# Graph attention with gated update: row sums and neighbour counts turned once and spread through DRAM

**Profiler page.** One profiled execution on the slowest core, in us unless ns is written; L12 is line 12 of the kernel. 1 busy time (PEld: TensorE's weight loads), 2 busy tenths in 40 slices (PEclk: granted clock), 3 DMA queues, 4 the chain that ended last, 5 costly groups with the idle time before them and its releaser, 6 DMA issues. The chain is left out here.

```text
span 2077.8 us, 24065 instructions
## 1 busy us (share of the span) xinstructions
PE 1825.3 (88%) x8509; PEld 882.3 (42%) x8509; DVE 1668.7 (80%) x2474; ACT 1404.1 (68%) x2061; POOL 240.7 (12%) x174
## 2 busy tenths in 40 slices
PE   5579999899888998889997998989988999988995
PEld 3234454344443354433543445433544435443442
DVE  3688888888878887888888888789888888889923
ACT  2587668775777757777588766876677775877621
POOL 0000020120210111120201202012011102012012
PEclk8558999999999999999999999999999999999997
DMA  6411342213312333113320233212321133201000
GB/s 177 124 64 62 77 117 91 73 43 90 112 51 73 71 87 106 41 73 76 107 91 22 84 86 100 86 72 54 89 102 61 63 87 96 101 22 32 1 21 21
DMA packets 61437, 156.29 MB, mean 75 GB/s; under 512 B 11633, under 2 KB 23410, under 8 KB 61298
## 3 DMA queue, kind: packets, MB, share of 16 engines
q1 hardware_dynamic: 56834, 137.94, 23.2%
q0 software_dynamic: 4480, 16.78, 2.2%
HBM read 87.31 MB, written 17.04 MB: 50 GB/s over the span
## 5 line engine op out<-in xcount | busy, mean ns | idle before, releaser
L885 ACT ACTIVATE scores<-scores,negmax 128x1024 f32<-128x1024 f32 x512 | 585.9, 1145 | 276.9 <-DVE negmax L1182 275.8
L1182 DVE CUSTOM_DVE_ANT_0 scores<-SP,bias 128x1024 f32<-128x1024 f32 x512 | 615.8, 1222 | 149.3 <-PE SP L422 111.8
L1143 DVE TENSOR_TENSOR ground<-ground,edge 128x1024 f32<-128x1024 f32 x512 | 621.4, 1267 | 85.9 <-ACT ground L856 85.5
L856 ACT ACTIVATE ground<-SP 128x1024 f32<-128x1024 f32 x512 | 497.6, 1028 | 230.1 <-PE SP L527 227.2
L422 PE MATMUL SP<-kst,qst 96*128 96x512 f32 x1024 | 446.6, 531 | 128.7 <-DVE negmax L1182 116.3
L527 PE MATMUL SP<-qst,kst 97*128 97x512 f32 x1024 | 366.9, 467 | 15.7 <-ACT ground L856 15.3
L422 PEld LDWEIGHTS SP<-kst,qst 96*128 96x128 f32 x1024 | 193.4, 207 | 329.9 <-DVE negmax L1182 216.4
L551 PE MATMUL GB<-ground,vals 128*32 128x512 f32 x2048 | 283.1, 626 | 11.2 <-DVE ground L1143 11.2
L527 PEld LDWEIGHTS SP<-qst,kst 97*128 97x128 f32 x1024 | 175.3, 197 | 235.3 <-ACT ground L856 180.7
L613 PE MATMUL GB<-edge,turned 128*128 128x512 bf16 x512 | 128.0, 393 | 3.8 <-ACT turned L971 3.3
L1402 POOL TENSOR_SCALAR small<-mv 128x4 f32<-128x4 f32 x16 | 9.7, 607 | 909.1 <-DVE mv L1076 909.1
(11 more groups left out here) (127 smaller groups left out, 1999.0 us busy)
## 6 DMA issues: line engine op xcount, KB each, us to landing
adj_n<-in_adj SPq DMA_DIRECT2D x64, 512.0 KB, 3.7
kst<-adj_t SPq DMA_DIRECT2D x128, 128.0 KB, 2.4
turned<-in_adjT SPq DMA_DIRECT2D x32, 512.0 KB, 4.4
qst<-scores SPq DMA_DIRECT2D x96, 128.0 KB, 2.4
xT<-in_xT SPq DMA_DIRECT2D x8, 1024.0 KB, 7.8
kst<-x1c SPq DMA_DIRECT2D x64, 128.0 KB, 2.4
qst<-final SPq DMA_DIRECT2D x128, 64.0 KB, 2.0
adj_t<-in_adjT SPq DMA_DIRECT2D x16, 512.0 KB, 4.5
```

Of the source, the lines that this page charges most:

```text
L856: act.activation(probs[q % PSLOTS][:, 2 * hp:2 * hp + 2, :], SP[p % 2][:, :].rearrange("p (h n) -> p h n", h=2), ACT.Exp).then_inc(s["prob ...
L885: act.activation(scores[u % SLOTS][:, :], scores[u % SLOTS][:, :], ACT.Exp, scale=-1.0, bias=negmax[:, h, t:t + 1], accum_out=rowsum[:, h, ...
L1143: dve.tensor_tensor(tile, tile, bc(edge[:, t, j % NH * HALF:(j % NH + 1) * HALF], [P, 2, HALF]), ALU.min).then_inc(s["prob_masked"], 1)
L1182: dve.tensor_tensor_reduce(out=scores[u % SLOTS][:, :], in0=SP[ring(u) % 2][:, :], in1=bias[t % BIAS_SLOTS][:, :], scale=-1.0, scalar=-NEG ...
```

**Starting point.**

| | us |
|---|---|
| median of 3 runs | 2082.17 (2081.67 to 2082.32) |
| the profiled execution | 2079.33 |
| its span in the trace | 2077.8 |
| TensorE matmuls busy | 1825.3 (88%) |
| VectorE busy | 1668.7 (80%) |
| ScalarE busy | 1404.1 (68%) |
| GpSimd busy | 240.7 (12%) |

**Computes.**

```python
# layer 0, x: (8, 1024, 256), 8 heads of 32
scores = einsum('bnhd,bmhd->bhnm', q, k) * scale
attn = softmax(where(adj == 0, -inf, scores), axis=-1)
h = einsum('bhnm,bmhd->bnhd', attn, v).reshape(b, n, d)
y = h @ Wo + bo + x
x1 = layernorm(y) * gamma + beta
# layer 1
weight = mask / (sum(mask, axis=-1, keepdims=True) + 1e-8)
agg = einsum('dbmn,bnh->bmdh', weight, x1)
out = relu(agg @ Wd.T + bd)
r = sigmoid(out @ Wri.T + bri + x1 @ Wrh.T + brh)
z = sigmoid(out @ Wzi.T + bzi + x1 @ Wzh.T + bzh)
n = tanh(out @ Wni.T + bni + r * (x1 @ Wnh.T + bnh))
return layernorm((1 - z) * n + z * x1) * gamma1 + beta1
```

**Change tried.** The reciprocal row sums of all eight heads are transposed once per graph by TensorE, copied to SBUF by ScalarE, stored to DRAM, and read back four times, each time with one row broadcast to the 32 partitions of each head. The counts are handled likewise, with two broadcasts to all 128 partitions. The products with broadcast columns and the ScalarE copies of their results are gone. Bank 3, free of them, takes every second projection of the next graph's queries and keys; the count of edges, its reciprocal and the moves of the stacked keys and queries stand at other places of the order. In the diff below the parts of `phase_a` that were only moved into functions of their own are left out.

```diff
+        sums_dram = nc.dram_tensor("sums_scratch", (H * NT, P), F32, kind="Internal").ap()
+        counts_dram = nc.dram_tensor("counts_scratch", (NT, P), F32, kind="Internal").ap()
+        sums_rows = bias[3][0:H * NT, 0:2 * P].bitcast(F32)
+        counts_rows = bias[2][0:NT, 0:2 * P].bitcast(F32)
...
+                def save_turned(name, dram, rows):
+                    sp.wait_ge(s[f"{name}_sb"], up(f"{name}_sb", 1))
+                    sp.dma_start(dram, rows).then_inc(s[f"{name}_out"], 16)
+
+                def spread_sums(j):
+                    g, nh = j // NH, j % NH
+                    if j > 0:
+                        sp.wait_ge(s["att_sb"], up("att_sb", j))
+                    for h in range(GH):
+                        row = (g * GH + h) * NT + 4 * nh
+                        sp.dma_start(recb[h * HD:(h + 1) * HD, :], sums_dram[row:row + 4, :].rearrange("t n -> (t n)").partition_broadcast(HD)
+                                     ).then_inc(s["rec_in"], 16)
+
+                def spread_counts(mh):
+                    if mh == 1:
+                        sp.wait_ge(s["att_sb"], up("att_sb", QUARTERS))
+                    sp.dma_start(recip[:, mh * HALF:(mh + 1) * HALF], counts_dram[4 * mh:4 * mh + 4, :].rearrange("t n -> (t n)").partition_broadcast(P)
+                                 ).then_inc(s[f"recip_in{mh}"], 16)
...
+                    save_turned("sums", sums_dram, sums_rows)
+                    sp.wait_ge(s["sums_out"], up("sums_out", 16))
...
+                    spread_sums(0)
+                    save_turned("counts", counts_dram, counts_rows)
+                    sp.wait_ge(s["counts_out"], up("counts_out", 16))
+                    spread_counts(0)
+                    spread_sums(1)
+                    if more_to_come:
                         sp.wait_ge(s["st_ps"], up("st_ps", PAIRS // 2))
                         for k in range(2):
                             move_part(0, k)
-                        move_second()
+                    spread_sums(2)
+                    if more_to_come:
+                        sp.wait_ge(s["st_ps"], up("st_ps", 3 * PAIRS // 4))
+                        move_part(1, 0, slice(0, HALF))
+                    spread_sums(3)
+                    if more_to_come:
+                        sp.wait_ge(s["st_ps"], up("st_ps", PAIRS))
+                        move_part(1, 1)
+                        move_part(1, 0, slice(HALF, N))
+                    spread_counts(1)
...
-                    if update and i > 0:
-                        pe.wait_ge(s["lo_made"], up("lo_made", i))
-                    elif i > 1:
+                    if i == 1 and update:
+                        pe.wait_ge(s["counts_sb"], up("counts_sb", 1))
+                    if i > 1:
                         pe.wait_ge(s["lo_made"], up("lo_made", i - 1))
-                    bank = 2 if update else 2 + i % 2
+                    bank = 2 + i % 2
...
                         pe.wait_ge(s["att_sb"], up("att_sb", 3))
-                        pe.wait_ge(s["rec_sb"], up("rec_sb", 4))
-                    if i == 1 and prepare:
-                        pe.wait_ge(s["lo_made"], up("lo_made", 8))
+                        if prepare:
+                            pe.wait_ge(s["lo_made"], up("lo_made", 8))
+                        else:
+                            pe.wait_ge(s["counts_sb"], up("counts_sb", 1))
...
-                        if t == 4:
...
-                            for i in range(4):
-                                for h in range(GH):
-                                    last = pe.matmul(GB[3][h * HD:(h + 1) * HD, i * P:(i + 1) * P],
-                                                     rowsum[:, g * GH + h, nh * 4 + i:nh * 4 + i + 1].broadcast_to([P, HD]),
-                                                     ident[:, :], start=True, stop=True)
-                            last.then_inc(s["rec_ps"], 1)
-                        if q == 6:
...
+                    def turn_sums():
+                        pe.wait_ge(s["recsum_made"], up("recsum_made", 0))
+                        if before:
+                            pe.wait_ge(s["nh_sb"], up("nh_sb", 0))
+                        pe.transpose(GB[3][0:H * NT, 0:P], rowsum[:, :, :].rearrange("p h t -> p (h t)"), ident[:, :]).then_inc(s["sums_ps"], 1)
+
+                    def turn_counts():
+                        pe.wait_ge(s["recip_made"], up("recip_made", 1))
+                        pe.transpose(GB[3][0:NT, 0:P], counts[:, :], ident[:, :]).then_inc(s["counts_ps"], 1)
...
+                    def others(q):
+                        if q == 1:
+                            turn_sums()
+                        if q == 5:
+                            count_edges()
+                        if q == 8:
+                            turn_counts()
...
-                    if attend:
-                        if prepare:
-                            pe.wait_ge(s["vals_sb"], up("vals_sb", 3))
-                        pe.wait_ge(s["recip_made"], up("recip_made", 1))
-                        turn_counts(1, 0)
...
+                def copy_turned(name, rows):
+                    act.wait_ge(s[f"{name}_ps"], up(f"{name}_ps", 1))
+                    act.wait_ge(s["score_sb"], up("score_sb", 0))
+                    act.activation(rows, GB[3][0:rows.shape[0], 0:P], ACT.Copy).then_inc(s[f"{name}_sb"], 1)
...
-                            if t == 5:
...
-                                act.activation(recb[:, :], GB[3][:, :], ACT.Copy).then_inc(s["rec_sb"], 1)
-                            if q == 14:
-                                turned_counts(0)
+                            if q == 2:
+                                copy_turned("sums", sums_rows)
+                            if q == 9:
+                                copy_turned("counts", counts_rows)
...
-                    if attend:
-                        act.wait_ge(s["att_sb"], up("att_sb", 4))
-                        turned_counts(1)
...
-                    dve.wait_ge(s["rec_sb"], up("rec_sb", j + 1))
+                    dve.wait_ge(s["rec_in"], up("rec_in", 16 * GH * (j + 1)))
...
-                            if q == 8:
+                            if q == 6:
...
-                            dve.wait_ge(s["recip_sb"], up("recip_sb", mh + 1))
+                            dve.wait_ge(s[f"recip_in{mh}"], up(f"recip_in{mh}", 16))
```

More of the change, by code:

```diff
@@ L84 @@
                 stack_moved11=192, sum_shifted=1, vals_ps=4, vals_sb=4)
[L85 to L90, removed]
+UPDATED = dict(agg_ps=4, agg_sb=4, att_sb=4, cnt_ps=1, cnt_sum=1, counts_out=16, counts_ps=1, counts_sb=1,
+               diff_made=4, eps_added=2, mv_made=8, n_made=4, new_made=4, nh_ps=4, nh_sb=4, ni_ps=4, normed=8,
+               out_sb=4, prob_made=64, prob_masked=64, prod_made=4, pv_done=32, r_ps=4, rec_in=256, recip_in0=16,
+               recip_in1=16, recip_made=1, rest_made=2, rstd_made=2, rt_made=4, s_made=4, st_ps=64, stats_made=8,
+               sums_out=16, sums_ps=1, sums_sb=1, t_made=4, wd_ps=4, x1T_ps=4, x1T_sb=4, x1_in=16, x1_saved=16,
+               x1a_late=4, x1a_made=1, x1b_made=2, x1c_made=2, xT_in=16, y_ps=4, y_sum=4, z_ps=4, zt_made=4)
 FINISHED = dict(eps2_added=1, fin_made=1, fin_normed=4, fin_ps=2, fin_saved=16, fin_scaled=1, mv2_made=4,
@@ L218, in graph_kernel @@
             score_ps score_sb exp_made shift_ps shift_sb shift_moved0 shift_moved1 recsum_made shift_rounded excess_made excess_exp sum_shifted
-            st_ps prob_made prob_masked pv_done att_sb rec_ps rec_sb
+            st_ps prob_made prob_masked pv_done att_sb sums_ps sums_sb sums_out rec_in
             y_ps y_sum mv_made eps_added rstd_made normed x1_made scaled x1a_made x1a_late rest_made x1b_made x1c_made x1_saved
-            x1T_ps x1T_sb cnt_ps cnt_sum recip_made recip_ps recip_sb agg_ps agg_sb wd_ps out_sb
+            x1T_ps x1T_sb cnt_ps cnt_sum recip_made counts_ps counts_sb counts_out recip_in0 recip_in1 agg_ps agg_sb wd_ps out_sb
             r_ps z_ps ni_ps nh_ps rt_made zt_made nh_sb t_made s_made n_made diff_made prod_made new_made
@@ L336, in phase_a @@
                             load_adj(b + 1, i)
+                    save_turned("sums", sums_dram, sums_rows)
+                    sp.wait_ge(s["sums_out"], up("sums_out", 16))
+                    if before:
+                        sp.wait_ge(s["agg_sb"], up("agg_sb", 0))
+                    else:
+                        sp.wait_ge(s["bo_in"], 64)
+                    spread_sums(0)
[4 more added lines that the diff above has]
+                    if more_to_come:
                         sp.wait_ge(s["st_ps"], up("st_ps", PAIRS // 2))
@@ L491, in attended @@
                     last.then_inc(s["y_ps"], 1)
-                def turn_counts(mh, bank):
-                    for i in range(4):
-                        last = pe.matmul(GB[bank][:, i * P:(i + 1) * P], counts[:, 4 * mh + i:4 * mh + i + 1].broadcast_to([P, P]),
```

(98 more changed lines are left out.)

**Outcome.** New time over old: 0.983, so faster.

The changed kernel takes 2048.82 us (2043.3 to 2052.15) against 2082.24 us before: a ratio of 0.983, 95% interval 0.981 to 0.986, so 1.7% faster, with an interval clear of 1. The profiled execution took 2046.85 us, with a span of 2045.4 us where the kernel before had 2077.8.

A forecast was written before the change was run, and what follows sets the result against it. TensorE was taken to set the attention stage's pace, with VectorE about 10 us behind. Per graph 3.9 + 2.1 + 0.9 - 0.8 = 6.1 us, three quarters counted, 4.6; 37 us over eight graphs gave 2045 us, between 2031 and 2066.

The forecast's parts named there:

- the mechanism of the forecast: In the attention stage TensorE sets the pace; VectorE follows with about 10 us of slack, the most a lighter TensorE can win.
- its length of a stage, about 105 us: The attention stage of one graph was taken to last about 105 us, eight times over.
- The trip through DRAM stays hidden: Sums are sent some 20 us ahead of use; 1.4 us to landing, as for the shifts, should stay hidden.
- The forecast's rival: Spreads queued behind moved keys and queries stall VectorE about 2 us per normalisation, 64 us in all: 2109 us; slower: 0.08.
- Row-sum products, 3.9 us a graph: Four groups of products leave each graph's attention stage; one delays the next scores by 0.98 us, together 3.9 us.
- cut the whole sum to three quarters: VectorE is near its own limit, so of 6.1 us per graph only three quarters, 4.6 us, were counted.
- has time to spare: ScalarE loses six copies per graph, but was said to have time to spare; no gain counted.
- The two small transposes, 0.3 us of TensorE: Two small transposes with their copies are added, estimated at 0.3 us of TensorE per graph.
- The new wait ahead of the first output projection: Bank 3 now holds the last projected block, so a new wait was allowed 0.5 us per graph.
- The first count products, 2.1 us: Their removal wins 2.1 us per graph before the next scores, of which 1.21 us is a wait for ScalarE's copy.
- The second count products, 0.9 us at most: Their removal from the next stage, after attention, is worth 0.9 us at most per graph.

**Why the forecast was right.**

The forecast was 2045 us (2031 to 2066) and faster; 2048.8 us was measured, against 2082.2 before, a gain of 33.4 us where 37 had been forecast.

**The main cause.** TensorE set the pace of the attention stage, and the change took work and waits out of its way. The eight attention stages fell from 808.5 to 770.7 us; 30.7 us of that are matmul time of TensorE (779.0 to 748.3) and 7.1 us time in which it stood idle. VectorE's wait for ScalarE, which in turn waits for TensorE's scores, fell from 85.9 to 45.6 us over the kernel. With all the old products, copies and waits put back beside the DRAM trip, the projections in one bank again and the count of edges at its old step, these stages took 808.5 us again. This is the mechanism of the forecast; its length of a stage, about 105 us, was that of a window around it, and the stage itself lasts 102 to 103 us.

**The trip through DRAM stays hidden: right.** In the graph looked at, the spreads are issued 16 to 25 us ahead of the normalisations that need them. Issue to landing took 2.0 us in the median and 7.0 at most (the store of the sums, 4.6 us behind the loads that open the stage), and no normalisation waited for a DMA. The Trainium skill, "Perfetto Trace Analysis", section "DMA Instruction — HWDGE (DVE, Sync)", says that a DMA that looks fast in the profile may still be waiting to be carried out, since the span shown for the instruction doesn't hold the movement of the data. The trace agrees: the spreads of the sums took 0.42 us each on the queue in the median, and landing, with the stores, 2.0. The forecast's rival was that spreads stuck in the queue behind the moves of keys and queries would stall VectorE and give 2109 us. One spread in the graph was stuck behind these moves, for 4.7 us, but it was still issued 17 us ahead of its use, so nothing stalled.

**Row-sum products, 3.9 us a graph: too large.** Put back alone, in a kernel with one bank for the projections, they lengthened an attention stage by 1.76 us (98.71 to 100.47), and TensorE's busy time by 2.88. The rest went into idle time, above all a wait of 1.0 us for the one bank that fell to 0.1; without that wait they may cost more, which was not measured. The forecast cut the whole sum to three quarters, because VectorE has its own limit; for these products it is under a half.

**ScalarE "has time to spare": wrong.** It stands idle for 27 us of a stage, yet five copies put back lengthened a typical stage by 0.8 us, and TensorE's wait for it grew from 0.4 to 1.2 us. Idle time in a stage isn't slack at a given place: two of the copies sit ahead of exponentials that TensorE awaits.

**The two small transposes, 0.3 us of TensorE: about 0.6.** What follows them starts 0.44 us (885.63 to 886.07) and 0.16 us (906.74 to 906.90) later than they do.

**The second bank: seen only as a cost.** The new wait ahead of the first output projection was allowed 0.5 us and measured 0.51. That the bank also frees the projections was not counted; with the projections put back in one bank the eight attention stages took 5.6 us more, with 1.0 us a graph of waiting for the bank, so the net is a gain. In the kernel before this wait was 0.1 us: the bank became short only once the other work had left TensorE.

**The first count products, 2.1 us: not measured alone.** What is left after the parts above is 10.0 to 13.2 us, 1.3 to 1.6 us a graph. A share in that size fits, and is by subtraction. The wait of TensorE ahead of these products, 9.7 us over the eight graphs of the kernel before, is gone with them.

**The second count products, 0.9 us at most: nothing.** Second stages with the same granted clock, the first line before, the second after, last the same without them:

```profile
1003.08:1143.29 140.21, 123.33 (x422) 0.98 0.23 75
501.72:641.91 140.19, 122.39 (x414) 0.98 0.24 77
```

Without them TensorE comes to the next scores earlier, and then waits for VectorE's maxima by as much longer; the scores 17.7 us into these two stages:

```profile
1020.83 0.73 PE L422 MATMUL SP<-kst,qst 96*128 96x512 f32 x2 [1.72 <-DVE negmax L1182]
519.46 0.74 PE L460 MATMUL SP<-kst,qst 96*128 96x512 f32 x2 [2.62 <-DVE negmax L1202]
```

**The sum came out close in part by luck.** 4.6 us a graph were forecast, 4.7 came in the attention stages: row-sum products worth less than thought and second count products worth nothing were made up for by copies and a bank whose gain had been counted as nothing, and the cut to three quarters came from no row. Then 7.3 us were lost in the second stages, which the forecast had not seen. The cause is TensorE's clock. The second stages of one kernel run through the same instructions, and two of the changed kernel, 140.19 us long (from 501.72) and 144.32 us (from 982.92), stay together to within 0.03 us for 92 us. There TensorE waits 2.77 us for ScalarE in both. In the longer one the products behind the wait run slowly; its TensorE timeline:

```profile
1074.43 3.78 PE L739 MATMUL GB<-ground,wd 128*128 128x512 f32 x4 [2.77 <-ACT ground L938]
1077.23 1.84 PE L460 MATMUL SP<-kst,qst 96*128 96x512 f32 x2
```

and in the shorter one:

```profile
593.23 1.98 PE L739 MATMUL GB<-ground,wd 128*128 128x512 f32 x4 [2.77 <-ACT ground L938]
594.65 1.04 PE L460 MATMUL SP<-kst,qst 96*128 96x512 f32 x2
```

The windows behind that wait give the mean granted clock (1.00 is 2.4 GHz and 0.50 is 1.2 GHz), first of the longer stage, then of the shorter:

```profile
1074.92:1080.92 6.00, 6.00 (x16) 0.56 0.00 0
1100.00:1106.00 6.00, 4.78 (x11) 0.72 0.02 5
```

```profile
593.72:599.72 6.00, 6.00 (x23) 1.00 0.00 1
599.72:618.72 19.00, 15.35 (x39) 0.91 0.09 29
```

At the first place the longer stage falls back by 2.8 us, at the second by 1.3 more. The shorter one has its stretch at 1.2 GHz elsewhere (0.50 from 609.2 to 612.6), and the 1.7 us that it loses there are gone by the next wait, in which the longer stage waits 1.53 us for VectorE (at 1098.22) and the shorter not at all. That the place is a matter of timing, and not of the second bank, is shown by one more copy of 0.42 us on VectorE in each attention stage: the second stages then took 991.9 us instead of 1004.9, and the kernel 2039.7 us instead of 2050.7. The Trainium skill, "TensorE: Matmul & The Clock Gate", "Part 1: The HAM clock gate", says that the clock has two levels, that recent activity releases it, and that the point where it turns differs from run to run. The trace agrees on the levels: the same four products took 3.78 us at a granted clock of 0.56 and 1.98 at 1.00. On what turns it these two stages say little: the same work and the same wait came before, and one fell to the lower level and the other not. What fixes the place in each graph stays open. The forecast couldn't have placed it, but the kernel before already had second stages between 140.2 and 146.0 us with the same instructions, and the forecast priced nothing for that.

**What to carry to other kernels.**

Where one engine sets the pace and the next is within some microseconds of it, don't count on all of a removed instruction's time (here products reckoned at 3.9 us were worth 1.76 in the one kernel where they were put back alone, and others reckoned at 0.9 nothing): ask which wait comes next and would take it up. Look at every engine in the chain, since a copy on an engine that idles a quarter of the stage still costs when it stands ahead of something awaited. A trip through DRAM can replace products with broadcast columns when the values are known early enough; here the shortest lead was 11.8 us, in the last graph, and how little would do was not tried. Judge an edit by the length of the stage that it touches: here two kernels whose attention stages differ by 5.6 us differed by 14.6 us in total the other way.

**What the runs showed of the hardware.**

- Second stages with the same instructions differ in length with the place of the lower clock: seven of the kernel before took 140.2 (three), 141.8 (two), 143.1 and 146.0 us. One kernel tends to repeat one length from graph to graph: six of seven at 140.2 with one bank for the projections, six of seven at 141.9 with the row-sum products put back beside that, both at a granted clock of 0.98. Over all kernels the sum of the seven went from 983.2 to 1010.6 us (the longest sum has the second count products in it), and added work can make a kernel faster (2050.7 to 2039.7 us).
- A row of 2 KB spread to 32 partitions, four such DMAs in a row, took about 1.7 us to issue (at 896.55, 922.05 and 966.89 us; 2.0 at 948.72, behind the moves) and, with the stores, 2.0 us in the median to land.
